# Rank products placed singly between the main products of the gate and up blocks

## What was changed

From the fourth tile of a half on (16 of 22 tiles), the rank products of gate stand in the gate block, one after the second and one after the third group of three main products, and those of up stand likewise in the up block. The last main product of a block now closes the sum and signals. The wait for `bl` moves to the head of the gate block; the waits for `tg` and `tu` are dropped there, since earlier tiles have waited for them.

```diff
+            def rank_pair(which, bank, s, h, p, stop):
+                tt = tg if which == 0 else tu
+                return nc.tensor.matmul(ps[:, bank, p * 2 * BT:(p + 1) * 2 * BT], bl[:, s, p, which],
+                                        tt[:, h, p * 2 * BT:(p + 1) * 2 * BT], start=False, stop=stop,
+                                        skip_group_check=True)
+
+            def gate_or_up(which, bank, s, h, within=False):
                 for c in range(KC):
-                    three(ps[:, bank], wgu_hi[:, s, which, c], wgu_lo[:, s, which, c],
-                          y_hi[:, c, half(h)], y_lo[:, c, half(h)], c == 0, False)
+                    last = three(ps[:, bank], wgu_hi[:, s, which, c], wgu_lo[:, s, which, c],
+                                 y_hi[:, c, half(h)], y_lo[:, c, half(h)], c == 0, within and c == KC - 1)
+                    if within and 1 <= c <= 2:
+                        rank_pair(which, bank, s, h, c - 1, False)
+                return last
...
-            def gate(q, s, h, first=False, late=False):
+            def gate(q, s, h, first=False, within=False):
                 n = 2 * q + s
                 pe.wait_ge(a_wg, n + 1)
                 pe.wait_ge(v_wg, n + 1)
+                if within:
+                    pe.wait_ge(v_bl, n + 1)
                 if not first:
                     pe.wait_ge(a_silu, n)
-                gate_or_up(0, GATE, s, h)
-                if not late:
+                last = gate_or_up(0, GATE, s, h, within)
+                if within:
+                    last.then_inc(s_g, 1)
+                else:
                     pe.wait_ge(v_bl, n + 1)
                     rank_part(0, GATE, s, h, s_g)
 
-            def up(q, s, h, first=False, late=False):
+            def up(q, s, h, first=False, within=False):
                 if not first:
                     pe.wait_ge(v_act, 2 * q + s)
-                gate_or_up(1, UP, s, h)
-                if late:
-                    pe.wait_ge(v_bl, 2 * q + s + 1)
-                    rank_part(0, GATE, s, h, s_g)
-                rank_part(1, UP, s, h, s_u)
+                last = gate_or_up(1, UP, s, h, within)
+                if within:
+                    last.then_inc(s_u, 1)
+                else:
+                    rank_part(1, UP, s, h, s_u)
...
                 for j in range(3, NJ):
-                    gate(*at(j), h, late=True)
-                    up(*at(j), h, late=True)
+                    gate(*at(j), h, within=True)
+                    up(*at(j), h, within=True)
                     down(*at(j - 1))
```

More of the change, by code:

```diff
@@ L511, in _ @@
             t_select(0, 1, SPARE)
-            def gate_or_up(which, bank, s, h):
-                for c in range(KC):
-                    three(ps[:, bank], wgu_hi[:, s, which, c], wgu_lo[:, s, which, c],
-                          y_hi[:, c, half(h)], y_lo[:, c, half(h)], c == 0, False)
+            def rank_pair(which, bank, s, h, p, stop):
[4 more added lines that the diff above has]
+            def gate_or_up(which, bank, s, h, within=False):
+                for c in range(KC):
+                    last = three(ps[:, bank], wgu_hi[:, s, which, c], wgu_lo[:, s, which, c],
[3 more added lines that the diff above has]
+                return last
             def rank_part(which, bank, s, h, done):
                 pe.wait_ge((a_tg, v_tu)[which], h + 1)
-                tt = tg if which == 0 else tu
                 for p in range(2):
-                    last = nc.tensor.matmul(ps[:, bank, p * 2 * BT:(p + 1) * 2 * BT], bl[:, s, p, which],
-                                            tt[:, h, p * 2 * BT:(p + 1) * 2 * BT], start=False, stop=(p == 1),
-                                            skip_group_check=True)
+                    last = rank_pair(which, bank, s, h, p, p == 1)
                 last.then_inc(done, 1)
-            def gate(q, s, h, first=False, late=False):
+            def gate(q, s, h, first=False, within=False):
                 n = 2 * q + s
```

## What the kernel has to compute

```python
def lora_add(base, inp, A, B):
    Ab = A[layer_idx][lora_indices]
    Bb = B[layer_idx][lora_indices]
    t = jnp.einsum('bri,bni->bnr', Ab, inp)
    return base + jnp.einsum('bor,bnr->bno', Bb, t) * SCALE
gate = lora_add(jnp.einsum('bnh,fh->bnf', x, W_gate), x, A_gate, B_gate)
up = lora_add(jnp.einsum('bnh,fh->bnf', x, W_up), x, A_up, B_up)
act = jax.nn.silu(gate) * up
down = lora_add(jnp.einsum('bnf,hf->bnh', act, W_down), act, A_down, B_down)
```

## Baseline

| | |
|---|---|
| time, median of 3 runs | 285.58 us (285.36 to 286.05) |
| the profiled execution: time, span | 285.58 us, 283.8 us |
| TensorE matmul busy | 278.7 us (98%), 1590 products |
| TensorE weight loads busy | 228.7 us (81%) |
| VectorE busy | 171.9 us (61%) |
| ScalarE busy | 128.4 us (45%) |
| GpSimd busy | 41.4 us (15%) |
| granted TensorE clock, mean | 0.997 |

### One profiled run, no edit

The page is one execution under the profiler, slowest core; times in us unless marked ns, Lnnn a source line. Parts: engine busy times, 40 slices in busy tenths (PEclk is TensorE's granted clock), DMA queues, the critical chain, the costliest instruction groups (busy, mean ns, idle before and its releaser), DMA issues.

```text
span 283.8 us, 4943 instructions
## 1 busy us (share of the span) xinstructions
PE 278.7 (98%) x1590; PEld 228.7 (81%) x1590; DVE 171.9 (61%) x293; ACT 128.4 (45%) x232; POOL 41.4 (15%) x37
## 2 busy tenths in 40 slices
PE   8999999999999999999999999999999999999994
PEld 3888888887888888888888888888888888888863
DVE  5999999889986543445533463656665543442154
ACT  2885997446665343234442251455233442232122
POOL 1200200049950000000000000008940000000000
PEclk9999999999999999999999999999999999999998
DMA  7964232223415434343336643136244244400004
GB/s 224 393 224 155 80 107 66 84 68 120 148 50 182 140 124 147 106 129 106 110 116 176 167 140 97 57 109 177 89 136 149 78 145 150 154 31 3 0 2 148
DMA packets 22699, 34.69 MB, mean 122 GB/s; under 512 B 2900, under 2 KB 14036, under 8 KB 22676
## 3 DMA queue, kind: packets, MB, share of 16 engines
q1 hardware_dynamic: 22260, 34.04, 38.2%
q10 hardware_dynamic: 416, 0.35, 0.4%
HBM read 32.29 MB, written 2.10 MB: 121 GB/s over the span
## 4 chain that ended last, share of the span: by engine, by line
PE 98%; DVE 0%; issue 0%
PE ps L373 27%; PE ps L374 27%; PE ps L375 27%; PE ps L523 4%; PE ps L402 3%; PE ps L556 2%; PE ps L392 1%; PE ps L384 1%; PE ps L590 1%; PE ps L581 1%; PE ps L481 1%; PE ps L625 1%; PE ps L455 1%; PE ps L493 1%; PE ps L492 1%; PE ps L632 0%
## 5 line engine op out<-in xcount | busy, mean ns | idle before, releaser
L373 PE MATMUL ps<-y_hi,wgu_hi 128*128 128x512 f32 x176 | 68.7, 391 | 0.0
L374 PE MATMUL ps<-y_lo,wgu_hi 128*128 128x512 f32 x176 | 68.7, 390 | 0.0
L375 PE MATMUL ps<-y_hi,wgu_lo 128*128 128x512 f32 x176 | 68.5, 389 | 0.0
L882 ACT ACTIVATE silu_g<-ps 128x512 f32<-128x512 f32 x22 | 13.1, 596 | 81.8 <-PE ps L523 81.7
L375 PEld LDWEIGHTS ps<-y_hi,wgu_lo 128*128 128x128 f32 x176 | 33.1, 188 | 6.9
L373 PEld LDWEIGHTS ps<-y_hi,wgu_hi 128*128 128x128 f32 x176 | 33.1, 188 | 6.8 <-issue 0.2
L374 PEld LDWEIGHTS ps<-y_lo,wgu_hi 128*128 128x128 f32 x176 | 33.1, 188 | 6.5
L373 PE MATMUL ps<-act_hi,wd_hi 128*128 128x512 f32 x88 | 34.8, 396 | 0.0
L374 PE MATMUL ps<-act_lo,wd_hi 128*128 128x512 f32 x88 | 34.5, 392 | 0.0
L375 PE MATMUL ps<-act_hi,wd_lo 128*128 128x512 f32 x88 | 34.3, 390 | 0.0
L962 DVE TENSOR_TENSOR wgu_lo<-wgu,wgu_hi 128x1024 fp32r<-128x1024 f32 x22 | 27.2, 1236 | 5.6 <-ACT wgu_hi L726 5.6
(11 more groups left out here) (153 smaller groups left out, 451.6 us busy)
## 6 DMA issues: line engine op xcount, KB each, us to landing
wgu<-wgu_dram SPq DMA_DIRECT2D x22, 512.0 KB, 3.5
blr<-bgu_dram SPq DMA_DIRECT2D x88, 64.0 KB
wd<-wd_dram SPq DMA_DIRECT2D x22, 256.0 KB, 3.8
y<-x_dram SPq DMA_DIRECT2D x4, 512.0 KB, 6.7
out_dram<-y SPq DMA_DIRECT2D x7, 256.0 KB, 3.3
w<-w_dram SPq DMA_DIRECT2D x2, 512.0 KB, 6.3
w_room<-w_dram SPq DMA_DIRECT2D x2, 512.0 KB, 8.3
bdr<-bd_dram SPq DMA_DIRECT2D x8, 128.0 KB
```

Of the source, the lines that this page charges most:

```text
L373: nc.tensor.matmul(out, w_hi, r_hi, start=start, stop=False, skip_group_check=True)
L374: nc.tensor.matmul(out, w_hi, r_lo, start=False, stop=False, skip_group_check=True)
L375: return nc.tensor.matmul(out, w_lo, r_hi, start=False, stop=stop, skip_group_check=True)
L882: nc.scalar.activation(silu_g[:, s], ps[:, GATE], ACT.Silu).then_inc(a_silu, 1)
```

## Timing with the edit

The edit cost 0.58% of the run time.

The changed kernel took 287.04 us (median of 12 runs, 286.55 to 289.43) and the kernel before, on the same chips, 285.81 us (12 runs). The ratio is 1.0058 with a 95% interval of 1.0045 to 1.0071: slower by 0.58%, and by 0.45% at least. The two medians by themselves lie 1.23 us apart, or 0.43%.

What follows compares the result with a forecast made beforehand. TensorE was taken as the bound, its chain 98% matmul. Of at most 0.8 us to be won over 16 tiles, 0.2 us was taken off 285.58 us, giving 285.4 us, range 284.6 to 286.3.

Steps and rivals of the forecast that it cites:

- the earlier wait for the adapter weights: Head of the gate block: weights written two tiles ahead, some 6 us of slack remain, so no stall.
- the earlier SiLU: In each late tile SiLU starts earlier, but off the chain, so no effect on the time was claimed.
- Four rank products and the down products behind them: End of the up block: 0.47 us against 0.453 and 2.75 against 2.72, an excess of about 0.05 us a tile.
- better packing: In 16 tiles, removing the excess of about 0.05 us a tile could win at most 0.8 us.
- a fifth to a third of it: Share of the 0.8 us over 16 tiles that the prediction took as won: 0.2 us.
- If a single one costs 0.01 us too much, four come to 0.04 us and little is won: Single rank products in gate and up blocks: splitting might keep 0.04 us of the excess of about 0.05 a tile.
- The pair on which it leaned: Two rank products alone in the kernel before: 0.24 us where 0.227 would be, an excess called nearly that of four.
- The slower way that was named: Each change between long and short products costs about 0.025 us, 0.10 a tile, giving 286.4 us; slower by over 0.3%: 0.16.

## Review

### Why the prediction was wrong

The main cause: each time TensorE goes back from a narrower product to full-wide ones, the next five or so of them start late by 1 to 9 ns each, 0.027 us in all where six or more full-wide ones follow. Where a second return comes three main products behind the first, the two cost 0.067 us together. The kernel before made one return in each late tile (the tiles from the fourth of a half on), behind its four rank products in a row, and paid 0.047 us beyond its columns; the changed one makes four and pays 0.133 us. The changed tile takes 8.747 us instead of 8.660, which over 16 tiles is 1.39 us or 0.49%, where 0.58% (0.45 to 0.71) was measured. With the four rank products made as wide as the main ones, in the very places of the change, this cost was gone (40 products in 9.07 us, 0.227 us each); with all four rank products in one row in the middle of the up block a tile took 8.66 us and the kernel 285.58 us, against 285.65 us before.

Point by point:

- TensorE bounds the kernel, and neither the earlier wait for the adapter weights nor the earlier SiLU counts: right. No idle time came into TensorE's stream, and the adapter weights were written 7 us before the wait. With the rank products in pairs, one pair in each block, which keeps the moved wait and the early SiLU, the kernel took 285.60 us against 285.65 us.
- Four rank products and the down products behind them cost some 0.05 us a tile beyond their columns: right, 0.047 us. That better packing could win no more than this stands. The forecast that a fifth to a third of it, 0.2 us, would be won had no row behind it, and the time rose instead.
- "If a single one costs 0.01 us too much, four come to 0.04 us and little is won": this step failed. The four single products cost 0.133 us a tile beyond their columns. The pair on which it leaned was priced by its own 0.24 us alone (0.24 - 0.227 = 0.013), while the four had been priced with the late products behind them. The slow stretch behind the pair was in the same trace: the twelve main products behind it run from 80.36 to 83.10 us, 2.74 us where 2.72 would be. With it a pair costs 0.033 us, and two pairs, one in each block, gave a tile of 8.68 us. A smaller group is thus not cheaper in proportion. Beyond its columns a lone product costs 0.027 us, a pair 0.033, four in a row 0.047: about 0.027 for the return and 0.007 for each further narrow product in the row. Dividing the four's 0.05 us by four, or the pair's by two, makes a cost that is mostly fixed look like a cost per product.
- The slower way that was named, 0.025 us for every return, 0.10 us a tile and 286.4 us, had the right mechanism, and nearly its price: single products at least six main products apart cost 0.027 us each, 0.107 us a tile. The changed kernel pays 0.133 us, as its two products in each block stand three main products apart; that brings the excess over the kernel before from 0.05 to 0.087 us a tile. It was given the lesser chance, though the trace of before held a pair's 0.033 us beside the four's 0.047. What that trace did not hold is the price of two returns close together. With 0.087 us for 0.05 its sum would have been 287.0 us; 286.4 us was too low, and the range ended at 286.3 us.

The Trainium skill, page "TensorE: Matmul & The Clock Gate", section "Back-to-back issue gap", puts the isolated gap of a matmul at 2.4 GHz at N/2.4 + 2.5 ns, by which one would estimate 109 ns for 256 columns and 216 ns for 512. A sum of such gaps over the same 40 products is the same in any order, so by it the change would cost nothing. The traces differ: 113 to 120 ns and 227 ns, and the order is worth 0.087 us a tile. The measurement decides.

Left open: what in the engine makes the products after a return late. A load of weights that does not fit under 0.113 us but would under 0.170 us is not the cause: with single products of 384 columns instead of 256 the tile took 8.97 us, still 0.13 us over its columns. The record of a load lasts 0.19 us, longer than either product and shorter than the 0.227 us of a full-wide one; no run has a narrower product that is longer than this record, so a part of the load in the cost is neither shown nor excluded. The Trainium skill, in section "LDWEIGHTS (loading the stationary operand)" of the same page, puts a load of 128 columns at 128/1.2 = 107 ns, close under the 113 ns of a 256-column product, which is what made that cause worth a run; the trace of before agrees so far that four loads and their products follow each other in 0.47 us, which leaves 120 ns at most for one. Open too is the rule for returns close together. With all four single products in the up block, each three main products behind the last, a return cost 0.020 us and the kernel took 286.29 us against 285.65 us; with two in each block, as in the changed kernel, it cost 0.033 us.

### What to carry to other kernels

In a stream bound by TensorE and like this one, count the places where narrow matmuls give way to wide ones, and put the narrow ones together: spread singly they cost more than in a row. Price a group by the distance from its start to a point some seven products behind it, not by its own stretch, and compare groups of different sizes on that footing before dividing by their number. A change that saves no column can win at most what the stream loses beyond its columns; here that was 0.047 us of an 8.66 us tile.

### What was not expected of the hardware

A change of width leaves a trail: behind a 256-column product the 512-column ones start up to 0.236 us apart instead of 0.227, for about five products, and then run on as before, with a full clock and no wait. Where a second narrow product follows three products behind the first, the nine that come behind it take 2.09 us for 2.04. It is 2.09 us behind 384 columns as well as behind 256. In the timeline a record 0.40 us long instead of 0.39 shows that a trail is there: the product behind it starts 0.231 us later or more. It does not show all of it, as some products 0.228 to 0.231 us apart have records of 0.39 us.
